# Cross-attention and mixture-of-experts layer: compact rotation tables and two key buffers in the key stage, attention transposes three units behind the scores

### What does this kernel compute?

```python
x = x + xattn(layernorm(x), ctx_4096, ctx_4096, positions, Wq, Wk, Wv, Wo)

def xattn(query, key, value, position_ids, Wq, Wk, Wv, Wo):   # 32 heads of 32, 8 key heads
    q = heads(query @ Wq, 32); k = heads(key @ Wk, 8); v = heads(value @ Wv, 8)
    cos, sin = rope_cos_sin(position_ids)      # angle = position * 10000 ** (-2i / 32), shared by all heads
    q = q * cos + rotate_half(q) * sin
    k = k * cos + rotate_half(k) * sin
    k = repeat(k, 4); v = repeat(v, 4)
    probs = softmax(q @ k.T / sqrt(32))
    return merge(probs @ v) @ Wo
```

### What was edited?

In the key stage the angles are computed on 512 columns: the four groups of 32 partitions each hold a quarter of the tokens, and the positions are loaded accordingly by four transfers. ScalarE takes the sines of these compact tables, and its own DMA queue writes them to DRAM (8 transfers) and, when these have landed, reads each table back into the four groups of 32 partitions of the full one (8 transfers). The rotated keys go to two buffers in turn, each with a semaphore of its own for its stores. The query stage, whose tiles now lie where both buffers were, waits for both semaphores on VectorE as well. In attention the transposes of a unit come three steps behind its scores, not two; the value products, the output products and the splits move one step later with them.

```diff
-        k_hi, k_lo = sb("k_hi", [P, 2, BLK], F32R), sb("k_lo", [P, 2, BLK], F32R)
+        k_hi = [sb(f"k_hi{i}", [P, 2, BLK], F32R) for i in range(2)]
+        k_lo = [sb(f"k_lo{i}", [P, 2, BLK], F32R) for i in range(2)]
...
-        angle = sb("angle", [P, NT])
-        turns = sb("turns", [P, NT])
+        PARTS = P // HD
+        PART = NT // PARTS
+        angle = sb("angle", [P, PART])
+        turns = sb("turns", [P, PART])
...
-                        sp.dma_start(pos, io["pos"].partition_broadcast(P)).then_inc(pos_in, 16)
+                        for i in range(PARTS):
+                            sp.dma_start(pos[i * HD:(i + 1) * HD, :], io["pos"][bass.ts(i, PART)]
+                                         .partition_broadcast(HD)).then_inc(pos_in, 16)
...
-                def store_keys(blk):
+                def store_keys(blk, half):
                     sp.wait_ge(split_done, blk * 4 + 4)
-                    for h, part in enumerate((k_hi, k_lo)):
+                    for h, part in enumerate((k_hi[half], k_lo[half])):
                         sp.dma_start(keep["k_scr"][h, :, bass.ts(blk, BLK)].rearrange("(c p) t -> p c t", p=P),
-                                     part[:].bitcast(F32)).then_inc(k_out, 16)
+                                     part[:].bitcast(F32)).then_inc(k_out[half], 16)
...
-                with sp.Fori(2, NBLK) as blk:
-                    load_block(blk)
-                    store_keys(blk - 2)
-                with sp.Fori(NBLK - 2, NBLK) as blk:
-                    store_keys(blk)
+                with sp.Fori(1, NBLK // 2) as pair:
+                    for half in range(2):
+                        load_block(pair * 2 + half)
+                        store_keys(pair * 2 + half - 2, half)
+                for half in range(2):
+                    store_keys(NBLK - 2 + half, half)
...
+                def pass_tables():
+
+                    act.wait_ge(tables_done, 2)
+                    for table, small in enumerate((angle, turns)):
+                        for i in range(PARTS):
+                            act.dma_start(keep["table_scr"][table, :, bass.ts(i, PART)],
+                                          small[i * HD:(i + 1) * HD, :]).then_inc(tables_out, 16)
+                    act.wait_ge(tables_out, 16 * 2 * PARTS)
+                    for table, full in enumerate((sin, cos)):
+                        for r in range(P // HD):
+                            act.dma_start(full[r * HD:(r + 1) * HD, :], keep["table_scr"][table]).then_inc(tables_in, 16)
...
-                act.wait_ge(angles_done, 1)
-                act.activation(sin[:], angle[:], ACT.Sin, scale=sign[:, 0:1]).then_inc(tables_done, 1)
                 act.wait_ge(angles_done, 2)
-                act.activation(cos[:], turns[:], ACT.Sin).then_inc(tables_done, 1)
+                act.activation(angle[:], angle[:], ACT.Sin, scale=sign[:, 0:1]).then_inc(tables_done, 1)
+                act.activation(turns[:], turns[:], ACT.Sin).then_inc(tables_done, 1)
+                pass_tables()
...
-                dve.wait_ge(tables_done, 2)
+                dve.wait_ge(tables_in, 16 * 2 * (P // HD))
...
                             if c == 0:
-                                dve.wait_ge(k_out, (blk + 1) * 32)
+                                dve.wait_ge(k_out[half], (pair + 1) * 32)
...
-                            dve.tensor_copy(k_hi[:, c, :], k_rot[:]).then_inc(split_done, 1)
+                            dve.tensor_copy(k_hi[half][:, c, :], k_rot[:]).then_inc(split_done, 1)
...
-        T_LAG = 2
+        T_LAG = 3
...
-        O_FIRST, O_STEPS = 1, UNITS // OUTS
+        O_FIRST, O_STEPS = 2, UNITS // OUTS
...
-            return (n - 4, n - 3) if n % 2 == 0 and n >= 4 else ()
+            return (n - 5, n - 4) if n % 2 == 1 and n >= 5 else ()
...
-            return (n - 6) // GROUP if n >= 6 and (n - 6) % GROUP == 0 else None
+            return (n - 7) // GROUP if n >= 7 and (n - 7) % GROUP == 0 else None
 
-        LAST = TOTAL + 2
+        LAST = TOTAL + 3
```

More of the change, by code:

```diff
@@ L111, in kv_stage @@
         v_ready, v_free, k_ready, k_free = sem("v_ready"), sem("v_free"), sem("k_ready"), sem("k_free")
+        tables_out = sem("tables_out")
+        tables_in = sem("tables_in")
         rope_step, split_done, k_out = sem("rope_step"), sem("split_done"), keep["k_out"]
@@ L132, in load, with load_block @@
                     sp.dma_start(raw[:, i, :, :], source[:, column].rearrange("(c p) t -> p c t", p=P)).then_inc(raw_in[i], 16)
-                def load_block(blk):
+                def load_block(blk, first=False):
                     for j in range(PAIRS):
-                        if isinstance(blk, int):
+                        if first:
                             sp.wait_ge((w_lo_done, c_lo_done)[j % 2], PAIRS // 2 + j // 2 + 1)
@@ L150, in _ @@
                     if j == PAIRS // 2 - 1:
-                        sp.dma_start(pos, io["pos"].partition_broadcast(P)).then_inc(pos_in, 16)
+                        for i in range(PARTS):
+                            sp.dma_start(pos[i * HD:(i + 1) * HD, :], io["pos"][bass.ts(i, PART)]
+                                         .partition_broadcast(HD)).then_inc(pos_in, 16)
                         sp.dma_start(freq[:], io["freq"]).then_inc(small_in, 16)
                         sp.dma_start(sign[:], io["sign"]).then_inc(small_in, 16)
-                def store_keys(blk):
+                def store_keys(blk, half):
                     sp.wait_ge(split_done, blk * 4 + 4)
-                    for h, part in enumerate((k_hi, k_lo)):
+                    for h, part in enumerate((k_hi[half], k_lo[half])):
                         sp.dma_start(keep["k_scr"][h, :, bass.ts(blk, BLK)].rearrange("(c p) t -> p c t", p=P),
-                                     part[:].bitcast(F32)).then_inc(k_out, 16)
-                load_block(1)
+                                     part[:].bitcast(F32)).then_inc(k_out[half], 16)
+                load_block(1, True)
                 for t in range(TPB):
@@ L283, in _ @@
                 dve.sem_inc(k_free, 4)
-                dve.sem_inc(k_out, 32)
+                for i in range(2):
+                    dve.sem_inc(k_out[i], 32)
                 for j in range(PAIRS):
@@ L288, in _ @@
                                       w_hi[:, 2 * j:2 * j + 2, :].bitcast(F32), ALU.subtract).then_inc(w_lo_done, 1)
-                dve.wait_ge(pos_in, 16)
+                dve.wait_ge(pos_in, 16 * PARTS)
                 dve.wait_ge(small_in, 32)
@@ L332, in _ @@
                             dve.wait_ge(rope_step, n * 4 + 4)
-                            dve.tensor_copy(k_hi[:, c, :], k_rot[:]).then_inc(split_done, 1)
+                            dve.tensor_copy(k_hi[half][:, c, :], k_rot[:]).then_inc(split_done, 1)
                             dve.wait_ge(split_done, n * 2 + 1)
-                            dve.tensor_tensor(k_lo[:, c, :], k_rot[:], k_hi[:, c, :].bitcast(F32),
+                            dve.tensor_tensor(k_lo[half][:, c, :], k_rot[:], k_hi[half][:, c, :].bitcast(F32),
                                               ALU.subtract).then_inc(split_done, 1)
@@ L399, in query_stage @@
         q_hi, q_lo = sb("q_hi", [P, 2, BLK], F32R), sb("q_lo", [P, 2, BLK], F32R)
+        other, left = sb("other", [P, 2, BLK]), sb("left", [P, 2, BLK])
         w_hi, w_lo = sb("w_hi", [P, KC, D], F32R), sb("w_lo", [P, KC, D], F32R)
@@ L402, in query_stage @@
         x_lo = sb("x_lo", [P, 2, KC, BLK], F32R)
-        other, left = sb("other", [P, 2, BLK]), sb("left", [P, 2, BLK])
         ident = keep["ident"]
@@ L443, in _ @@
                     store_q(NBLK - 2, c)
-                sp.wait_ge(keep["k_out"], 32 * (NBLK + 1))
+                for stored in keep["k_out"]:
+                    sp.wait_ge(stored, 32 * (NBLK // 2 + 1))
                 sp.wait_ge(t_ready, NBLK * TPB)
@@ L477, in _ @@
                     act.copy(w_hi[:, k, :], raw[:, k % WQ_RING, :]).then_inc(w_hi_done, 1)
-                act.wait_ge(keep["k_out"], 32 * (NBLK + 1))
+                for stored in keep["k_out"]:
+                    act.wait_ge(stored, 32 * (NBLK // 2 + 1))
                 with act.Fori(0, NBLK - 1) as blk:
@@ L592, in _ @@
                 split_w(dve, 7)
+                for stored in keep["k_out"]:
+                    dve.wait_ge(stored, 32 * (NBLK // 2 + 1))
                 with dve.Fori(0, NBLK - 1) as blk:
@@ L1626, in program @@
         scratch("q_scr", [2, D, NT])
+        scratch("table_scr", [2, HD, NT])
         scratch("xn", [NT, D])
@@ L1654, in program @@
         keep["q_in"] = [ctx.enter_context(nc.semaphore(f"q_in{i}")) for i in range(NKV // 2)]
-        keep["k_out"] = ctx.enter_context(nc.semaphore("k_out"))
+        keep["k_out"] = [ctx.enter_context(nc.semaphore(f"k_out{i}")) for i in range(2)]
         keep["q_out"] = [ctx.enter_context(nc.semaphore(f"q_out{i}")) for i in range(2)]
```

### What does the profiler show before the change?

One profiled execution on the slowest core, in us unless ns is written; L12 is line 12 of the kernel. 1 busy time (PEld: TensorE's weight loads), 2 busy tenths in 40 slices (PEclk: granted clock), 3 DMA queues, 4 the chain that ended last, 5 costly groups with the idle time before them and its releaser, 6 DMA issues. The chain is left out here.

```text
span 1196.6 us, 21687 instructions
## 1 busy us (share of the span) xinstructions
PE 1067.8 (89%) x7513; PEld 891.6 (75%) x7513; DVE 708.2 (59%) x1397; ACT 530.3 (44%) x1481; POOL 566.0 (47%) x774
## 2 busy tenths in 40 slices
PE   5978699999956899999999999986946999999995
PEld 5967578888845788888888888865825888887883
DVE  5976687584347688888888888855581222222221
ACT  4310311211146677777777777731531333333331
POOL 5521333544367666666665656630042444444442
PEclk9989799999978899999999999998957999999998
DMA  7431534624883937474847565048994888888885
GB/s 263 176 106 71 193 88 124 176 88 108 205 199 86 228 94 180 121 183 125 188 119 183 145 143 137 38 155 305 427 257 124 176 188 175 200 179 181 182 191 94
DMA packets 91470, 197.45 MB, mean 165 GB/s; under 512 B 8368, under 2 KB 50352, under 8 KB 89776
## 3 DMA queue, kind: packets, MB, share of 16 engines
q1 hardware_dynamic: 77840, 146.89, 42.9%
q0 software_dynamic: 13536, 49.29, 19.3%
HBM read 132.71 MB, written 63.44 MB: 164 GB/s over the span
## 5 line engine op out<-in xcount | busy, mean ns | idle before, releaser
L900 POOL TENSOR_SCALAR a_prob<-a_prob,a_inverse 128x256 f32<-128x256 f32 x512 | 241.3, 492 | 164.8 <-DVE a_inverse L912 164.8
L858 ACT ACTIVATE a_prob<-a_s,a_neg_max 128x256 f32<-128x256 f32 x512 | 236.1, 474 | 73.3 <-DVE a_neg_max L984 72.5
L806 PE MATMUL a_t<-ident,a_prob 128*128 128x128 f32 x1024 | 139.9, 281 | 24.5 <-POOL a_prob L900 23.7
L984 DVE TENSOR_REDUCE a_neg_max<-a_s 128x4 f32<-128x1024 f32 x128 | 152.9, 1195 | 6.8 <-PE a_s L795 6.8
L1514 PE MATMUL e_g<-gu,e_x_t 128*128 x752 | 152.4, 356 | 2.2 <-ACT e_x_t L1559 2.2
L1514 PEld LDWEIGHTS e_g<-gu,e_x_t 128*128 128x128 f32 x752 | 140.6, 193 | 16.5 <-issue 16.1
L806 PEld LDWEIGHTS a_t<-ident,a_prob 128*128 128x128 f32 x1024 | 117.4, 144 | 32.0 <-POOL a_prob L900 30.6
L1484 POOL DMA_INDIRECT out<-e_y,kept_token x47 | 74.5, 1586 | 104.8 <-DMA out<-e_y,kept_token 78.0
L836 PE MATMUL a_o<-a_w_hi,a_c_hi 128*128 128x512 f32 x256 | 112.1, 438 | 4.8 <-DVE a_x L932 4.1
L529 PE MATMUL q_q<-rounded,q_w_hi 128*128 128x512 f32 (+1 forms) x256 | 102.8, 402 | 2.9 <-DVE q_x_lo L565 2.9
L858 ACT ACTIVATION_READ_ACCUMULATOR a_prob<-a_s,a_neg_max 128x1 f32 x512 | 104.3, 204 | 0.0
(11 more groups left out here) (202 smaller groups left out, 1956.4 us busy)
## 6 DMA issues: line engine op xcount, KB each, us to landing
rounded<-q_scr SPq DMA_DIRECT2D x128, 256.0 KB, 5.4
gu<-gu SPq DMA_DIRECT2D x8, 1792.0 KB, 17.2
kv_raw<-ctx_t SPq DMA_DIRECT2D x16, 512.0 KB, 7.2
space<-x SPq DMA_DIRECT2D x16, 512.0 KB, 5.7
q_scr<-q_q_hi SPq DMA_DIRECT2D x32, 256.0 KB, 2.7
q_scr<-q_q_lo SPq DMA_DIRECT2D x32, 256.0 KB, 3.3
rounded<-k_scr SPq DMA_DIRECT2D x32, 256.0 KB, 8.4
a_x<-x SPq DMA_DIRECT2D x8, 1024.0 KB, 7.0
```

The source lines that it names most:

```text
L806: mm = pe.transpose(ps_t[:, c, r * P:(r + 1) * P], prob[:, n % RING, r, c * P:(c + 1) * P], ident[:])
L858: e = act.activation(prob[:, n % RING, r, :], ps_s[n % 2][:, r, :], ACT.Exp, bias=neg_max[:, n % RING, r:r + 1], accum_out=total[:, n % RI ...
L900: e = pool.tensor_scalar(prob[:, n % RING, r, :], prob[:, n % RING, r, :], inverse[:, n % RING, r:r + 1], 1.0, ALU.mult, ALU.mult)
L984: dve.tensor_reduce(neg_max[:, n % RING, :], ps_s[n % 2][:], AX.X, ALU.max, negate=True).then_inc(max_done, 1)
```

### How long did it take before?

| | before |
|---|---|
| median of three executions | 1197.69 us (1196.24 to 1198.36) |
| the profiled execution | 1198.34 us |
| its span in the profile | 1196.6 us |
| TensorE (PE) busy | 1067.8 us, 89% |
| VectorE (DVE) busy | 708.2 us, 59% |
| GpSimd (POOL) busy | 566.0 us, 47% |
| ScalarE (ACT) busy | 530.3 us, 44% |
| idle time of TensorE before the transposes of line 806 for GpSimd's result, whole span | 23.7 us |

### What happened to the run time?

Run time went down by 1.7%.

| | before | after |
|---|---|---|
| median | 1197.62 us (4 runs) | 1176.76 us (1175.12 to 1178.42, 4 runs) |
| ratio | | 0.9826, 95% interval 0.9814 to 0.9838 |
| the profiled execution, span | 1198.34, 1196.6 us | 1176.43, 1174.7 us |
| TensorE busy | 1067.8 us (89%) | 1060.7 us (90%) |

The kernel became 20.9 us faster; 26 us had been forecast, as 1172 us with a range of 1163 to 1184.

What follows compares the result with a forecast made beforehand. VectorE was taken to bound the key stage, with TensorE next, and waits for GpSimd's normalised rows attention's first batch. 1197.7 - 17 (key stage) - 7 (first batch) - 2 (later batches) = 1171.7 us; predicted 1172 us, range 1163 to 1184.

Steps and rivals of the forecast that it cites:

- the sum: Whole kernel: 1197.7 less 17 us for the key stage, 7 for attention's first batch and 2 for later batches, giving 1171.7 us.
- The key stage's term: Key stage: ends 18.5 us earlier at most; 17 taken, since ScalarE's 16 DMA issues and crowded queues may delay block 2.
- the account of attention: Attention: a lag of three gains 7 us of an 18.8 us wait in the first batch, 2 us in later batches.
- Two limits in the key stage: Key stage: VectorE sets the end at 122.95 us; once it is earlier, TensorE becomes the limit at 104.4 us.
- the 9.1 us stall: Key stage: TensorE's wait for a key bank, subtracted from 113.5 us to reach its predicted end at 104.4 us.
- The way to an earlier rotation: Key stage: angles about 7 us, normalisation ends near 50, tables land at 48 to 56, rotation starts some 15 us earlier.
- the forecast 50: Key stage: VectorE's first normalisation still needs x, so it ends near 50 us.
- Attention's first batch: First batch: lag of three spreads a loop over three units, then GpSimd's work limits; 7 us of TensorE's 18.8 us wait.
- the 9 us: Attention: the gains forecast together, 7 us in the first batch and 2 us in the later ones.

### Why the time lay within the range, and where attention fell short of the sum

The main cause of the 20.9 us is the key stage: with its two halves alone, attention as before, the kernel took 1180.92 us, 16.8 less, and in the trace of the whole change the query stage's first transposes come 18.0 us earlier (106.70 us and not 124.68). The lag of three brings the rest, 4.2 us as the difference of the two medians and 2.3 us (1.6 to 3.8) when it is made alone. The key stage's term was nearly right and attention's was not: the range would have held with no gain from attention at all (1197.7 - 17 = 1180.7 us), so that the time lies in it says nothing for the account of attention.

- **Two limits in the key stage: right, with one reading off.** The prediction put the end at VectorE's last key, with TensorE's products next behind it at 104.4 us, and took 17 us. For the 104.4 it took TensorE's 9.5 us wait off VectorE's end, but the wait ended at 124.68 us and TensorE was done at 115.19; less the 9.1 us stall that gives 106.1, and TensorE finished at 105.63. The ends of the two chains, in us, in the kernels that hold one or both halves:

| kernel | VectorE's last key | TensorE's last product | first transposes of the query stage |
|---|---|---|---|
| before | 122.95 | 115.19 | 124.68 |
| angles on 512 columns, one key buffer, lag of two | 115.86 | 107.40 | 117.59 |
| angles on 2048 columns, two key buffers, lag of two | 111.73 | 117.42 | 118.50 |
| both halves, lag of two | 101.40 | 106.50 | 107.57 |
| the whole change | 100.95 | 105.63 | 106.70 |

With the compact tables alone both chains came 7 to 8 us earlier, and VectorE, which still waited 4.5 to 5.5 us for key stores, stayed the last: 7.1 us gained. With two buffers alone only VectorE's chain came earlier, and TensorE, which still stalled for a key bank, became the last: 6.7 us gained. Together they gave 16.8 us, and 17.1 us at the first transposes against 7.1 and 6.2, since the end of a stage is the later of two chains.

- **The way to an earlier rotation: three steps wrong, at little cost.** The angles were to take about 7 us and took 16.3 (20.59 to 36.9). The tables were to land at 48 to 56 us and let VectorE start at 58.71. So rotation started 8.4 us earlier, not some 15. That the normalisation ended at 49.3 us, near the forecast 50, was luck: it began 9 us later than angles of 7 us would have let it, and took 12.3 us and not the 18.4 of before. It didn't wait for `x` but for the angles, right behind which it began, at 37.08 us. The late rotation cost little: TensorE ran dry at 58.86 us for want of the first bank and stalled 1.3 us. The timeline of ScalarE shows where the trip through DRAM spent its time: the sines, the writes, the reads issued when these had landed, and the next operation of ScalarE behind them.

```profile
37.02 0.72 ACT L216 ACTIVATE kv_angle<-kv_angle,kv_sign 128x512 f32<-128x512 f32 x1 [4.72 <-DVEq L332]
...
38.29 1.78 ACTq L196 DMA_DIRECT2D table_scr<-kv_angle  x4
...
45.94 1.73 ACTq L201 DMA_DIRECT2D kept_sin<-table_scr  x4
...
49.66 1.07 ACT L206 COPY space<-kv_v 128x512 f32<-128x512 f32 x2 [11.40 <-issue]
```

The writes took 7.65 us from the first issue until the reads could be issued, and the reads 12.8 us to VectorE's start at 58.71. The trip is 21.7 us from the first sine, longer than the 12.3 us of the normalisation that VectorE does beside it (37.08 to 49.3).

- **Attention's first batch: the mechanism was wrong, and the term with it.** The prediction saw a loop of exponentials, normalisation, transpose and copy that a lag of two spreads over two units, and took 7 us there, with GpSimd's own work as the next limit, and 2 us in the later batches. The first batch with its passage into the second gave 5.8 us, the later batches nothing, and the longer drain cost 1.1 us that the sum had left out: 4 to 5 of the 9 us. GpSimd's timeline after the change, three neighbouring units and a split (`a_c_lo`) between them, shows that the pace did not change:

```profile
350.54 1.84 POOL L925 TENSOR_SCALAR a_prob<-a_prob,a_inverse 128x256 f32<-128x256 f32 x4 [1.25 <-DVE a_inverse L937]
352.35 1.27 POOL L912 TENSOR_TENSOR a_c_lo<-a_c_raw,a_c_hi 128x512 fp32r<-128x512 f32 x1
353.83 1.84 POOL L925 TENSOR_SCALAR a_prob<-a_prob,a_inverse 128x256 f32<-128x256 f32 x4 [0.21 <-DVE a_inverse L937]
357.12 1.84 POOL L925 TENSOR_SCALAR a_prob<-a_prob,a_inverse 128x256 f32<-128x256 f32 x4 [1.44 <-DVE a_inverse L937]
```

Where nothing delays them the units follow 3.29 us apart, and so they did before the change; the same rows of before:

```profile
354.86 1.84 POOL L900 TENSOR_SCALAR a_prob<-a_prob,a_inverse 128x256 f32<-128x256 f32 x4 [1.25 <-DVE a_inverse L912]
358.15 1.84 POOL L900 TENSOR_SCALAR a_prob<-a_prob,a_inverse 128x256 f32<-128x256 f32 x4 [1.45 <-DVE a_inverse L912]
```

What sets 3.29 us is a loop of one unit between ScalarE and VectorE, in the timeline of all engines after the change: reciprocal, maximum, first exponential, next reciprocal.

```profile
353.56 0.18 DVE L937 RECIPROCAL a_inverse<-a_total 128x4 f32<-128x4 f32 x1 [1.40 <-ACT a_prob L883]
353.65 1.19 DVE L1009 TENSOR_REDUCE a_neg_max<-a_s 128x4 f32<-128x1024 f32 x1
...
354.88 0.47 ACT L883 ACTIVATE a_prob<-a_s,a_neg_max 128x256 f32<-128x256 f32 x1 [0.88 <-DVE a_neg_max L1009]
...
356.84 0.18 DVE L937 RECIPROCAL a_inverse<-a_total 128x4 f32<-128x4 f32 x1 [0.63 <-ACT a_prob L883]
```

The maximum of a unit stands behind the reciprocal of the unit before in VectorE's order, the reciprocal needs that unit's exponentials, and the next exponentials need the maximum: 0.09 + 1.23 + 1.96 = 3.28 us from start to start, whatever the lag. The Trainium skill says on its page "TensorE: Matmul & The Clock Gate", section "Architectural detail: the array is 16× 32×32, not 1× 128×128", that the queues of ScalarE and VectorE are strictly first in, first out. This trace agrees for VectorE: the scores that TensorE made from 354.26 to 355.00 us lay ready, and their maximum began at 356.94 us, right behind the reciprocal of 356.84. With the maximum put ahead of the reciprocal in the changed kernel, nine of the first 16 steps from one reciprocal to the next took 2.07 to 2.61 us, where none had taken less than 3.27, and the kernel took 1169.96 us, 6.8 us less than the change itself. So GpSimd, busy 81% of the changed kernel's first batch, was not yet the limit.

What a lag of three removes is the stall behind GpSimd's extra work. In the first batch GpSimd also splits weights (2.4 us) and head outputs (1.3 us), and with a lag of two ScalarE's copy of a transposed unit, which stands ahead of the next exponentials, waited for it. ScalarE waited 16.6 us for transposes around the first batch before the change and 1.6 us after it, and TensorE's 18.8 us of waits for GpSimd are gone. Of the first 16 steps from one reciprocal to the next, nine were longer than 3.3 us before (3.83 to 4.94) and four after (3.94 to 4.42), and the same four with the lag made alone. Since the loop of 3.29 us remains beneath, only 4.7 us of them came back by the 17th unit.

- **Left open.** The lag made alone gained 2.3 us in the median of ten, though its trace, of the fastest of the ten, shows 4.6 us in attention. Where the other executions lose the difference was not traced. Nor is it settled where the exchange of maximum and reciprocal gains the rest of its 6.8 us: its trace, of the slowest of four, is only 3.2 us shorter, with 2.3 us gained in the first batch, 2.3 in the later ones and 2.3 lost in the drain. What holds the slow steps that remain with it was not tested.

### What carries over to other kernels?

Price a stage by its two latest chains, and write down where both end for each part of a change: here either part alone gave 7.1 or 6.7 us, since one chain still ended late, and both together 16.8 us. Before crediting a deeper software pipeline, look for a loop of one unit through the engines' program order, and check that the period between units is the one that the deeper lag divides. A detour through DRAM is priced from the first write to the last landing and set against the work beside it, here 21.7 us against 12.3.

### What did the runs show of the hardware?

VectorE's angle steps on 512 columns took 2.5 to 2.7 us while GpSimd ran its subtractions (2.1 us in the mean of the three of line 326), and a step like them 0.43 us between two of GpSimd's stretches. The timeline of VectorE after the change:

```profile
21.04 2.68 DVE L322 TENSOR_SCALAR kv_angle<-kv_angle,kv_freq 128x512 f32<-128x512 f32 x1
23.76 2.51 DVE L323 TENSOR_SCALAR kv_turns<-kv_angle 128x512 f32<-128x512 f32 x1
26.30 0.43 DVE L324 TENSOR_SCALAR kv_turns<-kv_turns 128x512 f32<-128x512 f32 x1
...
33.12 2.50 DVE L327 TENSOR_SCALAR kv_angle<-kv_angle 128x512 f32<-128x512 f32 x1
```

GpSimd's timeline in that stretch:

```profile
21.04 4.95 POOL L231 TENSOR_TENSOR kv_c_lo<-kv_raw,rounded 128x1024 fp32r<-128x1024 f32 x2 [1.45 <-ACT rounded L213]
26.78 8.56 POOL L231 TENSOR_TENSOR kv_c_lo<-kv_raw,rounded 128x1024 fp32r<-128x1024 f32 x3 [0.79 <-ACT rounded L189]
```

The 0.43 us step falls into GpSimd's pause from 25.99 to 26.78 us. A quarter of the columns therefore made the angles only 16.3 us long instead of 27.4: in such a stretch the number of VectorE's operations counted more than their size, as a step on 2048 columns had taken 3.3 us beside GpSimd. The Trainium skill says on its page "SBUF — State Buffer", section "Who interferes with whom", that VectorE and GpSimd share a pair of ports, and that a VectorE instruction in a mode with two ports contends for it: whichever engine issues first holds the pair for its whole instruction, and the other fully blocks. These rows agree with it: 2.5 us is about one of GpSimd's subtractions (4.95 us for two).
